# Two graph layers on eight cores: order of the opening stores and loads, and the output projection placed behind the last value product

### What does this kernel compute?

```python
# layer 0
h = max(layernorm(x), 0)
adj_hat = adj + eye;  d = (rowsum(adj_hat) + 1e-8) ** -0.5
x = x + relu((d[:, None] * adj_hat * d[None, :]) @ h @ weight)
# layer 1
h = max(layernorm(x), 0)
q, k, v = ((h @ W.T).reshape(128, 3327, 8) for W in (Wq, Wk, Wv))
a = softmax(einsum('dnh,dmh->dnm', q, k) * 128 ** -0.5 + adj + adj, axis=2)
out = einsum('dnm,dmh->dnh', a, v).reshape(3327, 1024)
x = x + out @ Wo.T
```

### What was edited?

In the opening, ScalarE issues the last query, key and value stores inside the loop of `extra_weights`, and the value loads of the second piece are issued by SyncE in the first eight steps of the main loop. The key loads for the end columns are shared between two queues; the third block of keys and the second block of queries are loaded at units 12 and 18. At the end, the last block's heads are stored by two queues. All four row tiles are loaded inside the loop (the last two some steps after the last block but one has ended), ahead of the last block's store. They are transposed and multiplied in the same block as the main loop, right behind the last value product. The 32 output rows that depend on the last block (8 heads with 4 rows each) are read again by five small loads, computed again and written over. The spare places in DRAM that the early load would read are filled with ones at the beginning.

```diff
+            TE = TOKENS // NE
+            SEG, AFFECTED = 8, 3
+            FIRST_ROW = (GH * (NG - 1) * N + (NBL - 1) * QB) // P - 1
+            SEG_STEP = N // P + 1
+            FR, FO = AFFECTED + 2, AFFECTED + 1
...
+                for a in range(0, QB, P):
+                    w = min(P, N - (NBL - 1) * QB - a)
+                    last = o_heads[:, GH * (NG - 1):HEADS, (NBL - 1) * QB + a:(NBL - 1) * QB + a + w]
+                    sp.dma_start(last, ones[0:H + 1, 0:w].unsqueeze(1).to_broadcast((H + 1, GH, w))).then_inc(s_sp, 16)
...
+                            max_keys_end(act, 0, [1])
...
-                first_loads(act, 1)
+                max_keys(act, 0, 1, [1])
...
-                            group_values(act, 0, 1, range(2 * (i - 4), min(5, 2 * (i - 3))))
-                    store_last(act)
-                    store_planes(act, NW - 2)
-                    store_values(act, NW - 2)
+                            store_last(act)
+                            store_planes(act, NW - 2)
+                        if i == 5:
+                            store_values(act, NW - 2)
                     act.wait_ge(s_xo, 1)
...
+                def load_fixed(eng, i):
+                    eng.dma_start(fix_in[SEG * i:SEG * (i + 1), :, :], bass.AP(oh_t, (FIRST_ROW + i) * P, [[SEG_STEP * P, SEG], [GP, H + 1], [1, P]])).then_inc(s_fin, 16)
...
-                                sp.dma_start(o_heads[:, ds(g * GH + d, 1), at:at + w].rearrange("r d m -> r (d m)"), o_sb[par][row:row + H + 1, 0:w]).then_inc(s_os[par], 16)
+                            for d in range(GH // 2 if n == NG * NBL - 1 else GH):
+                                store_head(sp, n, d)
...
+                            sp.dma_start(fix_x1[:], bass.AP(x1_t, (FIRST_ROW + 1) * F, [[F, FO], [SEG_STEP * F, SEG], [1, F]])).then_inc(s_fx, 16)
+                        def load_late(t):
+                            if t == EARLY:
+                                wait(sp, s_xs, 16)
+                                for par in range(2):
+                                    wait(sp, s_os[par], 128 * ((NG * NBL - par) // 2))
+                            sp.dma_start(oh_in[t - EARLY][:], oh_rows[t * TE:(t + 1) * TE + 1, :, :]).then_inc(s_again[t - EARLY], 16)
+                        def store_rows():
+                            for t in range(NE):
+                                wait(sp, s_add, t + 1)
+                                sp.dma_start(out[t * TE:(t + 1) * TE, :], res[:, t, :]).then_inc(s_out, 16)
...
+                            if p == STEPS - 4 * JB + AFTER + 7:
+                                load_late(EARLY)
+                            if p == STEPS - 4 * JB + AFTER + 11:
+                                load_late(EARLY + 1)
...
-                        max_keys_end(sp, 0)
-                        first_loads(sp, 0)
+                        max_keys_end(sp, 0, [0])
+                        max_keys(sp, 0, 1, [0])
                         for u in range(LEAD):
                             max_loads(sp, u)
+                            if u in (12, 18):
+                                wait(sp, s_t, u - 2)
+                            if u == 12:
+                                max_keys(sp, 0, 2)
+                            if u == 18:
+                                max_queries(sp, 0, 1, 1)
...
-                            if 1 <= p < 4:
-                                group_values(sp, 0, 1, [p + 4])
+                            if p < GH:
+                                group_values(sp, 0, 1, [p])
                             if p == 5:
                                 group_keys(sp, 0, 2)
                             if 10 <= p < 10 + GH:
                                 group_values(sp, 0, 2, [p - 10])
                         wait(sp, s_early, 16 * (2 * EARLY + 3))
                         wait(sp, s_xs, 16)
+                        wait(sp, s_fx, 16)
                         for par in range(2):
                             wait(sp, s_os[par], 64 * NG * NBL)
+                        for i in range(FR):
+                            load_fixed(sp, i)
+                        store_rows()
+                        wait(sp, s_out, 16 * NE)
+                        wait(sp, s_fadd, 1)
+                        sp.dma_start(bass.AP(out.tensor, FIRST_ROW * F, [[F, FO], [SEG_STEP * F, SEG], [1, F]]), fix_res[:]).then_inc(s_out, 16)
+                        wait(sp, s_out, 16 * NE + 16)
...
+                        act.wait_ge(s_oc, NG * NBL)
+                        for d in range(GH // 2, GH):
+                            store_head(act, NG * NBL - 1, d)
+                        for t in range(1, NE):
+                            for j in range(2):
+                                act.wait_ge(s_tr4, 2 * t + j + 1)
+                                if t >= 2:
+                                    act.wait_ge(s_sel4, 2 * (t - 2) + j + 1)
+                                nc.scalar.activation(oh_part[t % 2][:, 4 * j:4 * j + 4, :], turned_heads(t, j)[:, :, 0:TE], ACT.Copy, scale=give[:, 0:1]).then_inc(s_tp, 1)
+                        for j in range(2):
+                            act.wait_ge(s_ftr, j + 1)
+                            nc.scalar.activation(fix_part[:, 4 * j:4 * j + 4, :], fix_turned(j)[:, :, 0:SEG * FO], ACT.Copy, scale=give[:, 0:1]).then_inc(s_fpart, 1)
...
+                        def normalise(t):
+                            if t < EARLY:
+                                dve.wait_ge(s_early, 16 * (2 * EARLY + 3))
+                            else:
+                                dve.wait_ge(s_again[t - EARLY], 16)
+                            nc.vector.reciprocal(heads_sum(t), heads_sum(t)).then_inc(s_div, 1)
+                            dve.wait_ge(s_div, 2 * t + 1)
+                            nc.vector.tensor_tensor(heads_out(t), heads_out(t), heads_sum(t).unsqueeze(1).to_broadcast((TE + 1, H, P)), ALU.mult).then_inc(s_div, 1)
+                        def combine(t):
+                            for j in range(2):
+                                heads = slice(4 * j, 4 * j + 4)
+                                if t == 0:
+                                    dve.wait_ge(s_tr4, j + 1)
+                                    nc.vector.tensor_scalar(oh_part[0][:, heads, :], turned_heads(0, j)[:, :, 0:TE], give[:, 0:1], None, ALU.mult).then_inc(s_pt, 1)
+                                    dve.wait_ge(s_pt, j + 1)
+                                else:
+                                    dve.wait_ge(s_tp, 2 * (t - 1) + j + 1)
+                                if t >= 2 and j == 0:
+                                    dve.wait_ge(s_prod, t - 1)
+                                nc.vector.scalar_tensor_tensor(oh_T[t % 2][:, heads, :], turned_heads(t, j)[:, :, 1:TE + 1], give[:, 1:2],
+                                                               oh_part[t % 2][:, heads, :], ALU.mult, ALU.add).then_inc(s_sel4, 1)
+                        def add_rows(t):
+                            dve.wait_ge(s_prod, t + 1)
+                            nc.vector.tensor_tensor(res[:, t, :], x1s[:, t, :], X[1][0:TE, t % 2, 0:F], ALU.add).then_inc(s_add, 1)
                         for j in range(BIAS_MOVES, JOBS):
+                            turn = j - (JOBS - 10)
                             nc.vector.tensor_copy(*bias_ready(dve, j)).then_inc(s_b[j % 3], 1)
-                            t, turn = divmod(j - (JOBS - 8), 4)
-                            if 0 <= t < EARLY and turn == 0:
-                                dve.wait_ge(s_early, 16 * (2 * EARLY + 3))
-                                nc.vector.reciprocal(early_sum[t], early_sum[t]).then_inc(s_div, 1)
-                            if 0 <= t < EARLY and turn == 2:
-                                dve.wait_ge(s_div, 2 * t + 1)
-                                nc.vector.tensor_tensor(early_out[t], early_out[t], early_sum[t].unsqueeze(1).to_broadcast((TE + 1, H, P)), ALU.mult).then_inc(s_div, 1)
+                            if turn in (1, 2, 6, 7):
+                                normalise((1, 2, 6, 7).index(turn))
+                        for t in range(NE):
+                            combine(t)
+                            if 0 < t < NE - 1:
+                                add_rows(t - 1)
+                        dve.wait_ge(s_fin, 16 * FR)
+                        nc.vector.reciprocal(fix_rec[:], fix_in[:, H, :]).then_inc(s_frec, 1)
+                        dve.wait_ge(s_frec, 1)
+                        for j in range(2):
+                            heads = slice(4 * j, 4 * j + 4)
+                            nc.vector.tensor_tensor(fix_in[:, heads, :], fix_in[:, heads, :], fix_rec[:].unsqueeze(1).to_broadcast((SEG * FR, 4, P)), ALU.mult).then_inc(s_fno, 1)
+                        add_rows(NE - 2)
+                        add_rows(NE - 1)
+                        for j in range(2):
+                            heads = slice(4 * j, 4 * j + 4)
+                            dve.wait_ge(s_fpart, j + 1)
```

(138 more changed lines are left out.)

1 line of the change is left out of this document (removed).

### What did one profiled run look like?

One profiled execution on the slowest core, in us unless ns is written; L12 is line 12 of the kernel. 1 busy time (PEld: TensorE's weight loads), 2 busy tenths in 40 slices (PEclk: granted clock), 3 DMA queues, 4 the chain that ended last, 5 costly groups with the idle time before them and its releaser, 6 DMA issues. The chain is left out here.

```text
span 1936.7 us, 49733 instructions; the slowest of 8 cores (1924.9 to 1936.7 us)
## 1 busy us (share of the span) xinstructions
PE 1772.3 (92%) x19589; PEld 707.8 (37%) x19589; DVE 1747.2 (90%) x2871; ACT 1648.7 (85%) x3196; POOL 1233.9 (64%) x1862
## 2 busy tenths in 40 slices
PE   4348689999999999999999999999999999999997
PEld 3113123333333343334333333333333433334334
DVE  5876989999999999999999989999999999999913
ACT  3114119999999999999999979999999999999995
POOL 6223857667776777667776757677766777677700
PEclk9558558999999999999999989999999999999999
DMA  9995596444344444444365774443444434444231
GB/s 300 329 332 156 120 158 143 118 126 119 103 128 120 118 123 118 118 123 124 102 144 140 126 149 133 115 123 107 124 127 120 111 112 133 115 120 119 79 99 27
DMA packets 247721, 261.49 MB, mean 135 GB/s; under 512 B 97022, under 2 KB 220535, under 8 KB 243775
## 3 DMA queue, kind: packets, MB, share of 16 engines
q1 hardware_dynamic: 228453, 251.16, 47.0%
q10 hardware_dynamic: 19034, 7.16, 2.2%
HBM read 249.92 MB, written 8.33 MB: 133 GB/s over the span
## 5 line engine op out<-in xcount | busy, mean ns | idle before, releaser
L694 DVE CUSTOM_DVE_ANT_0 swept<-X,adj_row 128x1024 f16<-128x1024 f32 x1248 | 1461.9, 1221 | 45.0 <-PE X L727 37.7
L1152 ACT ACTIVATE prob<-S 128x512 f32<-128x512 f32 x2704 | 1403.3, 594 | 26.4 <-PE S L1229 14.6
L1249 PE MATMUL O<-prob,v_pad 128*32 128x256 f32 x10816 | 866.5, 392 | 19.3 <-ACT o_sb L1180 19.3
L1229 PE MATMUL S<-q_blk,k_res 60*128 60x256 f16 x5408 | 866.1, 274 | 17.5 <-ACT S L1166 6.7
L727 PE MATMUL X<-mk,mq 40*128 40x512 f16 x2496 | 769.8, 395 | 18.4 <-DVE m_part L694 15.2
L653 POOL TENSOR_TENSOR sums<-sums 128x512 f32<-128x512 f32 (+4 forms) x520 | 315.7, 607 | 353.6 <-DVE sums L691 318.8
L727 PEld LDWEIGHTS X<-mk,mq 40*128 40x128 f16 x2496 | 229.1, 94 | 550.7 <-DVE m_part L694 355.4
L655 POOL TENSOR_SCALAR sums<-sums 128x512 f32<-128x512 f32 (+4 forms) x520 | 364.3, 701 | 45.5
L1229 PEld LDWEIGHTS S<-q_blk,k_res 60*128 60x128 f16 x5408 | 308.2, 95 | 140.9 <-ACT prob L1152 97.5
L1249 PEld LDWEIGHTS O<-prob,v_pad 128*32 128x32 f32 x10816 | 213.6, 108 | 310.8 <-issue 283.5
L658 POOL TENSOR_TENSOR sums<-sums 128x512 f32<-128x512 f32 (+3 forms) x416 | 288.9, 695 | 34.8
(11 more groups left out here) (108 smaller groups left out, 473.6 us busy)
## 6 DMA issues: line engine op xcount, KB each, us to landing
adj_key<-in_adj_keys SPq DMA_DIRECT2D x338, 256.0 KB, 4.0
adj_row<-in_adj SPq DMA_DIRECT2D x156, 512.0 KB, 4.1
row<-in_adj_own SPq DMA_DIRECT2D x26, 1664.0 KB, 11.8
adj_end<-in_adj SPq DMA_DIRECT2D x52, 128.0 KB, 2.2
mq<-q_planes SPq DMA_DIRECT2D x49, 64.0 KB
out_planes<-o_sb SPq DMA_DIRECT2D x192, 9.0 KB
q_blk<-q_planes SPq DMA_DIRECT2D x78, 32.0 KB
k_res<-k_planes SPq DMA_DIRECT2D x15, 128.0 KB
```

Of the source, the lines that this page charges most:

```text
L694: nc.vector.tensor_tensor_reduce(out=swept[u % 2][:], in0=X[u % 2][:], in1=adj_row[gi % 3][:].rearrange("p (a b) -> p a b", a=2), scale=1. ...
L1152: nc.scalar.activation(prob[born(j, d // 4) % QR][:, d % 4, :], S[b][:], ACT.Exp, scale=2.0).then_inc(s_e[b], 1)
L1229: done = nc.tensor.matmul(S[b][:, t * QB:(t + 1) * QB], k_res[base:base + KR, d // 2, (2 * s + t) * P:(2 * s + t + 1) * P], q_blk[n % 2][b ...
L1249: done = nc.tensor.matmul(O[32 * d:32 * d + 32, 0:QB], v_pad[:, 2 * s + t, 4 * q + d, :], prob[born(j, q) % QR][:, d, t * QB:(t + 1) * QB] ...
```

### How long did it take before?

| | |
|---|---|
| device time, median of 3 | 1934.93 us |
| profiled execution, its own time | 1938.51 us |
| its span, slowest core (core 1) | 1936.7 us (cores 1924.9 to 1936.7) |
| TensorE busy in core 1's span | 1772.3 us, 92% |
| VectorE busy | 1747.2 us, 90% |
| ScalarE busy | 1648.7 us, 85% |
| GpSimd busy | 1233.9 us, 64% |
| TensorE, 190 to 310 us | 90.6 us busy, granted clock 0.50 from 200 to 300 |
| TensorE, 400 to 500 us | 98.19 us busy, granted clock 1.00 |
| TensorE, 1905 to 1937 us | 22.05 us busy, granted clock 0.89 |

### What was expected?

The lockstep of TensorE, VectorE and ScalarE was taken to bound the kernel between about 310 and 1860 us, untouched by the change; savings at its ends, 5.5 + 1 + 6.4 = 12.9 us off 1934.9, gave 1922.0 us, range 1914 to 1930.

### Faster or slower?

The edit saved 0.68% of the run time.

The changed kernel took 1921.88 us (median of 4 runs, 1921.02 to 1922.32) against 1934.74 us before; ratio 0.9932, 95% interval 0.9915 to 0.9949. That is 12.9 us less. The profiled execution had a span of 1920.5 us on its slowest core (again core 1; cores 1906.9 to 1920.5).

The account below looks back on a forecast made before the run.

Parts of the forecast that it names:

- The waiting store: Start: value-row store issued ahead of value loads, so ScalarE's first bias copy starts near 278.5 instead of 283.95; 5.5 us less.
- The opening loads: Start: four loads taken out of the opening burst shorten the 3.5 us wait for the end keys; 1 us less.
- The closing part: End: four tiles follow the last value product at once, then 32 rows are repeated, ending 1928.3 instead of 1934.7; 6.4 us less.
- a tile's products: End, TensorE: 0.92 us per tile, a quarter of 3.66, besides 0.95 us of transposes; 9 us estimated for all four tiles.
- The repair: End: repeat for 32 rows behind the four tiles, with reciprocal, two multiplies, turn, product and sum; about 4.7 us, to 1928.3.
- The feared loss: First loop steps: value loads stall SyncE, bias rows come late, 32-row repeat waits for small loads; 1940 us; slower 0.05.

### Why was the prediction right, and where its terms were off?

The kernel took 1921.88 us where 1922.0 was forecast. The two main mechanisms were right. That the sum came within 0.2 us is luck: the gain at the end was put 1.7 us too high, and other terms and variation between executions made it up.

**The main cause.** The change takes two waits out of the ends of the kernel. At the start, the first score products waited for ScalarE's first bias copy, and this copy for a store of value rows that stood behind loads on the same queue. From TensorE's zeroing of its banks to that bias copy went 7.8 us before and 1.6 after in the mean of the cores, 6.2 us less. At the end, the last block's output was stored and landed before anything was transposed; now all rows are transposed and multiplied at once, and 32 of them are done again. From the last copy out of PSUM to the end went 21.6 us before and 16.9 after, 4.7 less. About 1 us comes from the opening loads.

Each was tried alone, on a chip where the kernel before took 1937.4 us (medians): with only the stores and value loads moved 1931.8 us, with only the closing part new 1932.2, with only the opening loads changed 1936.9. These three gains add up to 11.3 us; the whole change gave 12.9 us in the first measurement and 11.1 on another chip, known to within about 3.3 and 6 us. The interval of each part's time alone still includes no change; what shows the parts is the stretches of the traces, where the new lengths repeat on all eight cores (1.0 or 1.7 us at the start, 16.8 to 17.0 at the end).

**The waiting store, forecast 5.5 us, measured 6.2.** Right in mechanism and nearly in size. The forecast was read from core 1, where it was 5.9. It put the new start of the bias copies at the extra row's product on ScalarE; that copy had itself been held by the queue (11.1 us of issue time ahead of it), and without it the zeroing products came last (2.3 us of wait). The old wait had a mean of 6.9 to 7.8 us in the three kernels with the old order, so the gain is 5.3 to 6.2.

It is not only that the loads were in the way: in the new order the stores hold the issuing queue for 12.1 and 8.5 us, as the loads had for 13.7 before. The DMA engines are full from 240 to 270 us in both kernels (core 1: share 1.10, 1.28 and 1.08 before, 1.14, 1.13 and 0.98 after, in stretches of 10 us), so the order decides which transfers are through first. With the stores ahead but the value loads still on ScalarE's queue the wait was 3.8 us: two thirds of the gain come from the order alone. The Trainium skill, DMA: Bandwidth & Descriptors, section "Issuing engines are not separate DMA queues", says that transfers of all issuing engines share the same 16 DMA engines and that a second issuer saves only issue time. By that rule moving the loads to SyncE could give back issue time alone, and the trace agrees: what was left with them on ScalarE was idle time marked "issue", 3.6 and 1.9 us on core 2.

**The opening loads, forecast 1 us, measured 0.7 alone and 1.1 to 1.6 together with the moved stores.** The forecast took 1 of the 3.5 us wait for the end keys and gave no reason for the size. The wait went, but on core 1 one of 2.7 us for a bias row (these loads alone) or of 2.0 us for queries (whole change) came.

**The closing part, forecast 6.4 us, measured 4.7.** This is the term that was mis-sized.
- The forecast took a tile's products to be a quarter of a group of 3.66 us, 0.92 us. The group of 32 products is two tiles of 16, not four of 8, so a tile's products take 1.83 us. Each of the 8 products of a tile stands as two records. The Trainium skill, FP8 and Floating Point Precision, section "TensorE Precision Notes", counts four passes for true fp32. An estimate from it, 8 products of 128 columns in four passes at 2.4 GHz, is 1.7 us, and the trace with 1.83 at a granted clock of 1.00 agrees. TensorE worked on the four tiles almost without a gap until 10.9 us behind the last copy, where the forecast had 9.
- The repair was forecast behind the tiles, at 4.7 us. It took 5.6 (1912.52 to 1918.10), but overlapped: its reciprocal began 8.9 us behind the last copy, beside the tiles' last products, and 3.5 us passed from the end of those products to its sum. Its 8 products alone take 1.9 us, although they give 32 rows instead of 104. Tiles and repair together ended 14.5 us behind the last copy instead of 13.6, 0.9 us late.
- The last store ends 2.4 us behind the last sum, where it had been 2.0: 0.4 us.
- The old stretch was taken from core 1, 22.0 us; on four of the eight cores it was 21.1, and the mean is 21.6: 0.4 us.

Together 0.9 + 0.4 + 0.4 = 1.7 us less gain than forecast, on the mean core. It was made up by 0.7 us more at the store, some tenths at the opening loads, and by variation between executions that is as large.

**What the forecast did not see at the end: the clock.** Before, TensorE had no work for 6.3 us ahead of the first transpose, and its granted clock was 0.50 from 1920 to 1924 us: 16 transposes took 3.06 us, and they stand in the chain that ended last. In the changed kernel TensorE goes on without the pause, the granted clock stays 1.00, and the same 16 take 0.94 + 0.88 us. So up to 1.2 us of the 4.7 can be the clock's. It is likely less: VectorE took up the next tile at 1925.23, and that tile's load, issued at 1920.23, took at least 4.3 us to land, so by these figures only about 0.7 us on core 1 were there to be lost (an estimate). No run separates this.

**The feared loss** did not come. The forecast's strongest way to the other side was that the value loads would stall SyncE in the first steps, bias rows come late, and the repair wait for its small loads. None of this held up the end. The value loads did hold SyncE, for up to 2.9 us on core 1 and 4.3 on core 4 for three in a row, but the loop was not longer (1623.4 us against 1625.5). With the last stores on one queue the small loads came 1.7 us later relative to the last copy and the end moved by 0.1 us: VectorE and TensorE were still busy with the tiles.

**What stays open.** Why the mean loop was 1623 us in one kernel and 1627 in another. Whether the first sweep, 3.6 us earlier in the profiled execution after, has anything to do with the change: in all five profiled kernels with both opening parts it began at 191.6 to 193.8 us in the mean of the cores and in the other five at 194.5 to 196.1, and from 40 to 140 us the DMA engines moved 336 to 341 GB/s in the first and 329 to 333 in the others. But four of the first five ran on a chip of their own, so the chip is not told from the change. How much of the gain at the end is the clock's.

### What carries over to other kernels?

Where an engine's first real instruction waits for a store, look at what stands ahead of that store on its queue, and whether anyone needs that sooner; here the loads put ahead fed a later part of the first block, and issuing them inside the loop cost nothing that shows. An end that must wait for the last block can often be done for all rows at once from old data, and only the affected rows repeated; the price of the repeat is its chain (3.7 us here), not its size. A pause ahead of the last products can cost more than its own length: look at the granted clock behind it. When a duration is divided out of a merged row, check by the count how many pieces it holds.

### What did the runs show of the hardware?

In the changed kernel one store of 512 KB held the issuing queue for 12.1 us and another for 8.5, while the issue just ahead of them, of the same size, took 0.56 us. The windows of core 1 from 240 to 270 us (columns: window, its length, busy us and count of PE, PEld, DVE, ACT and POOL, granted clock, DMA share, GB/s) show the DMA engines full (a share near 1 or a little above it), at first with only 102 GB/s; of the packets from 236 to 270 us four in five were under 512 B. With 0.56 us for one issue and 12.1 for the next of the same size, the issue time here tells of the load ahead, not of the instruction that is shown.

```profile
240.00:250.00 10.00, 9.14 (x35) 2.77 (x33) 10.00 (x18) 1.20 (x2) 5.00 (x12) 0.50 1.14 102
250.00:260.00 10.00, 8.49 (x39) 2.45 (x38) 8.67 (x17) 0.60 (x1) 8.26 (x14) 0.67 1.13 207
260.00:270.00 10.00, 9.35 (x39) 2.44 (x37) 9.92 (x18) 0.39 (x1) 4.58 (x7) 0.50 0.98 315
```

The time of fp32 products on TensorE did not follow their result rows: with 128 columns streamed, the 16 records of a tile of 104 rows took 1.91 us where they stand alone (at 1908.44 us), and the 16 of the repair's 32 rows 1.91 too.

TensorE's granted clock was 1.00 up to the last value product of the kernel before and 0.50 from 1920 to 1924 us, after 6.3 us without work. Eight transposes then took 1.5 us (half of 3.06), and 0.95 later, at 1.00.
